# Gate biases loaded in two halves and weight low parts ahead of the tile tables, in a gated attention and MoE kernel

**Profiler page.** One profiled execution on the slowest core, in us unless ns is written; L12 is line 12 of the kernel. 1 busy time (PEld: TensorE's weight loads), 2 busy tenths in 40 slices (PEclk: granted clock), 3 DMA queues, 4 the chain that ended last, 5 costly groups with the idle time before them and its releaser, 6 DMA issues.

```text
span 387.4 us, 6767 instructions
## 1 busy us (share of the span) xinstructions
PE 324.6 (84%) x1637; PEld 254.1 (66%) x1638; DVE 245.3 (63%) x618; ACT 122.6 (32%) x214; POOL 165.5 (43%) x169
## 2 busy tenths in 40 slices
PE   2977998998998999869238999999999995079896
PEld 2645677676766678758236777777777774057775
DVE  2167568585758166586953677676776768546663
ACT  2446474374335415323130112211122111012221
POOL 4247135034015522176630444444434443677760
PEclk9999999998899669695657999999999999559999
DMA  4590030030004110357877334333343332368882
GB/s 154 182 316 3 0 111 0 2 105 5 1 0 137 37 44 5 105 159 263 265 245 211 122 122 143 139 123 122 122 147 137 122 122 88 99 195 242 249 238 83
DMA packets 33610, 48.08 MB, mean 124 GB/s; under 512 B 3372, under 2 KB 23224, under 8 KB 33592
## 3 DMA queue, kind: packets, MB, share of 16 engines
q1 hardware_dynamic: 22336, 23.61, 19.8%
q0 software_dynamic: 4096, 12.59, 10.6%
q10 hardware_dynamic: 7160, 11.67, 8.0%
HBM read 30.29 MB, written 17.56 MB: 124 GB/s over the span
## 4 chain that ended last, share of the span: by engine, by line
PE 58%; DVE 12%; DMA 10%; issue 9%; POOL 5%; ACT 3%; SPq 1%; POOLq 1%; ACTq 1%; DVEq 0%
PE ps L1460 25%; PE ps L1265 6%; PE ps L1295 6%; PE ps L1323 4%; PE ps L1279 3%; POOL w_rows L564 3%; PE ps L1250 3%; DMA w_rows<-in_L_ffn_b 3%; PE ps L1495 2%; DMA x_all<-in_x 2%; DMA w_rows<-routed_g,result_id 2%; PE ps L1164 2%; PE ps L1450 2%; PE ps L1345 2%; DVE xm L809 2%
## 5 line engine op out<-in xcount | busy, mean ns | idle before, releaser
L1460 PE MATMUL ps<-w_parts,xs_hi 128*128 x312 | 95.9, 411 | 1.7 <-DVE xs_lo L1074 1.7
L546 POOL TENSOR_TENSOR qo_t<-qo_t,sig 128x512 f32<-128x512 f32 x39 | 50.4, 1292 | 79.3 <-ACT sig L744 79.3
L1460 PEld LDWEIGHTS ps<-w_parts,xs_hi 128*128 128x128 f32 x312 | 55.0, 191 | 15.2 <-issue 6.1
L744 ACT ACTIVATE sig<-sig 128x512 f32<-128x512 f32 x39 | 24.7, 632 | 103.2 <-DVE sig L1084 101.2
L1460 PE MATMUL ps<-w_parts,xs_lo 128*128 x156 | 49.1, 396 | 0.0
L1084 DVE TENSOR_TENSOR sig<-ps,w_rows 128x512 f32<-128x512 f32 x39 | 27.0, 692 | 23.4 <-POOL qo_t L546 20.0
L564 POOL DMA_INDIRECT w_rows<-routed_g,result_id x32 | 35.5, 1108 | 12.5 <-issue 8.8
L493 POOL TENSOR_TENSOR w_parts<-work_lo,w_parts 128x512 fp32r<-128x512 f32 x16 | 20.7, 1297 | 36.2 <-ACT work_lo L637 36.2
L1460 PEld LDWEIGHTS ps<-w_parts,xs_lo 128*128 128x128 f32 x156 | 29.7, 190 | 6.6
L817 DVE TENSOR_REDUCE row_max<-ps 128x8 f32<-128x512 f32 x32 | 21.9, 685 | 15.8 <-PE ps L1265 15.8
L1495 PE MATMUL ps<-fwo_t,sig 128*128 128x256 f32 x128 | 31.9, 396 | 0.0
(11 more groups left out here) (174 smaller groups left out, 560.3 us busy)
## 6 DMA issues: line engine op xcount, KB each, us to landing
routed_g<-qo_t ACTq DMA_DIRECT2D x39, 256.0 KB, 2.2
w_rows<-in_L_ffn_W SPq DMA_DIRECT2D x8, 1024.0 KB, 5.9
bo_b<-routed_x SPq DMA_DIRECT2D x20, 128.0 KB, 2.0
v_blk<-routed_x SPq DMA_DIRECT2D x19, 128.0 KB, 2.0
x_all<-in_x SPq DMA_DIRECT2D x4, 512.0 KB, 8.5
b_linear<-in_L_ffn_b SPq DMA_DIRECT2D x4, 512.0 KB, 4.7
w_rows<-in_L_ffn_b SPq DMA_DIRECT2D x1, 2048.0 KB, 9.8
out<-qo_t SPq DMA_DIRECT2D x16, 128.0 KB, 3.5
```

The lines of the kernel that those rows point to most:

```text
L546: nc.gpsimd.tensor_tensor(hidden[:, s], hidden[:, s], sig[:, s], ALU.mult).then_inc(hidden_ready, 1)
L744: nc.scalar.activation(sig[:, s], sig[:, s], ACT.Sigmoid).then_inc(sig_ready, 1)
L1460: last = nc.tensor.matmul(bank, xpart[:, s, d], wpart[:, bass.ds(e, 1), d, w].rearrange("p o n -> p (o n)"), start=(k == 0 and d == 0), st ...
```

**Old kernel.**

- time, median of 3: 391.58 us (389.28 to 393.14)
- span of the profiled execution: 387.4 us
- TensorE busy: 324.6 us (84%)
- VectorE, GpSimd, ScalarE busy: 245.3, 165.5, 122.6 us
- tables done on VectorE (L1051): 192.31 + 0.24 us
- last scatter issued, first token load issued: 197.45, 200.07 us
- first tokens transposed for the loop (L1450): 202.45 us
- product that precedes the third tile's transpose: ends at 210.64 us
- granted clock 193.00:202.40, 202.40:208.00, 208.00:213.60: 0.50, 0.50, 0.99

**Reference program.**

```python
x = x + tanh(g_xattn) * xattn(layernorm(x), ctx, ctx, ...)
# ffn, on h = layernorm(x):
gate_scores = softmax(h @ Wg.T); topk_val, topk_idx = top_k(gate_scores, 2)
topk_val = topk_val / (topk_val.sum(-1, keepdims=True) + 1e-9)
comb = (one_hot(topk_idx, 8) * topk_val[..., None]).sum(-2)
for e in range(8):
    y = h @ W1[e].T + b1[e]          # 1024 columns: linear half, gate half
    a, b = split(y, 2)
    out += ((a * sigmoid(b)) @ Wo.T + bo) * comb[..., e:e+1]
x = x + tanh(g_ffn) * out
```

**Change tried.** The one 2 MB load of the gate biases becomes two of 1 MB, experts 0 to 3 and 4 to 7. SyncE issues the first when 28 of the 32 weight groups have been transposed (the first row buffer is then free), ahead of its pads, and the second behind its pads, when all 32 have been. Both now stand ahead of the first token loads. On VectorE the low parts of the last eight groups stand between the pad table and the tile tables; they stood behind them. On ScalarE the high parts of the last four groups stand ahead of its four pads; they stood behind.

```diff
--- before.py
+++ after.py
@@ -67,6 +67,9 @@
 ROUTED = (TOP_K * TOKENS + EXPERTS * (P - 1)) // P
 
 TABLE_PADS, TABLES = 1, 3
+
+
+B1_LOADS = 6
 
 
 SLOTS2 = 2
@@ -370,11 +373,15 @@
             load_b1(b1_linear, 0, 4, 2)
 
 
+            sp.wait_ge(w1_turned, ALL_GROUPS - GROUPS)
+            load_b1(b1_gate, 1, 0, EXPERTS // 2)
             sp.wait_ge(tables_ready, TABLE_PADS)
             sp.wait_ge(zeros_ready, 1)
             for e in range(EXPERTS // 2):
                 row = sp.value_load(pad_row_id[0:1, e:e + 1], min_val=0, max_val=EXPERTS * REGION - P)
                 sp.dma_start(routed_x[bass.ds(row, P)], zeros).then_inc(padded, 16)
+            sp.wait_ge(w1_turned, ALL_GROUPS)
+            load_b1(b1_gate, 1, EXPERTS // 2, EXPERTS // 2)
             sp.wait_ge(padded, EXPERTS * 16)
             sp.wait_ge(tables_ready, TABLES)
 
@@ -389,8 +396,6 @@
             for i in range(2):
                 sp.dma_start(xs[i], routed_x[bass.ds(first_rows[i], P)]).then_inc(xs_loaded[i], 16)
 
-            sp.wait_ge(w1_turned, ALL_GROUPS)
-            load_b1(b1_gate, 1, 0, EXPERTS)
             with sp.Fori(0, (ROUTED - 3) // 2) as r:
                 for s in range(2):
 
@@ -729,15 +734,14 @@
             router_exp(3)
             late_parts(3)
             late_parts(4)
-            late_parts(5)
+            for n in range(5, 8):
+                late_parts(n)
 
             act.wait_ge(tables_ready, TABLE_PADS)
             act.wait_ge(zeros_ready, 1)
             for e in range(EXPERTS // 2, EXPERTS):
                 row = act.value_load(pad_row_id[0:1, e:e + 1], min_val=0, max_val=EXPERTS * REGION - P)
                 act.dma_start(routed_x[bass.ds(row, P)], zeros).then_inc(padded, 16)
-            for n in range(6, 8):
-                late_parts(n)
 
             def gate(i, s):
                 act.wait_ge(gate_biased, i + 1 + SLOTS2)
@@ -1020,6 +1024,8 @@
             linked()
             link(nc.vector.tensor_reduce(n_tiles[:], fill, AX_X, ALU.add))
             nc.vector.tensor_copy(pad_row_id[:], pad_row[:]).then_inc(tables_ready, 1)
+            for n in range(4, 8):
+                late_rests(n)
             linked()
             link(nc.vector.tensor_tensor(base_mul, lower_expert[:], n_tiles[:].unsqueeze(1).to_broadcast([P, EXPERTS, EXPERTS]), ALU.mult))
             linked()
@@ -1049,9 +1055,6 @@
             link(nc.vector.scalar_tensor_tensor(tile_row, tile_base, float(P), tile_expert, ALU.mult, ALU.add))
             linked()
             nc.vector.tensor_copy(tile_row_id, tile_row).then_inc(tables_ready, 1)
-
-            for n in range(4, 8):
-                late_rests(n)
 
             link(nc.vector.scalar_tensor_tensor(region_shift[:], base[:], float(P), region_start[:], ALU.mult, ALU.subtract))
             linked()
@@ -1077,7 +1080,7 @@
 
                 e = dve.value_load(tile_expert_id[0:1, bass.ds(i, 1)], min_val=0, max_val=EXPERTS - 1)
 
-                dve.wait_ge(b1_loaded, 5 * 16)
+                dve.wait_ge(b1_loaded, B1_LOADS * 16)
                 dve.wait_ge(b_done, i + 1)
 
                 dve.wait_ge(hidden_ready, i + 1)
```

**Estimate beforehand.** The prediction took the hand-over's chain of waits, last scatter, first token loads, then gate biases, as the bound. +3.0 - 1.1 gave about +1.9 us, 391.6 becoming 393.4; it predicted 393.2 us, range 389.3 to 396.5.

**Effect.** Change in run time: +1.3%.

The changed kernel took 394.88 us (393.38 to 397.28, 4 runs) against 390.82 us (389.28 to 393.14, 4 runs) for the kernel before: ratio 1.0126, 95% interval 1.0081 to 1.0171. It is slower by 4.1 us by the medians, and by 4.9 us (3.2 to 6.7 us) by the ratio and its interval. The profiled execution of the changed kernel has a span of 394.0 us, 6.6 us more than the 387.4 us of before; as single executions vary by some microseconds, the spans serve to find the place, and the medians and the ratio to give the size.

A forecast was written before the change was run, and what follows sets the result against it.

The forecast's parts named there:

- The main one: Hand-over to the expert loop: both bias halves ahead of the first token load make the first tokens land 3 us later.
- the scatters slow down under the biases: Setup's token scatters: the condition for a result slower by over 1%, chance 0.22; no size given.
- The gain: Start of the expert loop: with biases already there, the third tile's gate product starts about 212.5 instead of 213.60, worth 1.1 us.
- the tables cost nothing: VectorE in setup: low parts push the tables from 192.55 to about 198.4, ahead of the scatter's landing at 199.86; no cost.
- the landing of what the token loads wait for: Before the first token load: scatter lands at 199.86, ScalarE's pads near 201.5; first tokens near 205.5, 3 us later.

**Why the time landed in the range although the path to it was mis-sized.**

The forecast was 393.2 us with a range of 389.3 to 396.5 us, mildly slower; measured were 394.88 us against 390.82 us. The direction was right, the size was not: the sum gave +1.9 us, and the kernel is 4.1 us slower by the medians and 4.9 us by the ratio. (391.6 and 1.9 make 393.5 us; the sum was written as 393.4 and the forecast as 393.2 us.) Two of the sum's terms held. The main one, 3.0 us until the first tokens are transposed, was less than half of what was measured, 6.5 us (202.45 to 208.99 us). That the time still fell into the range is in good part luck: the range was 7.2 us wide on account of the spread of executions (3.9 us over three of the kernel before), and a delay twice as long fitted into it. The forecast gave a chance of 0.22 to more than 1% slower, on the condition that the scatters slow down under the biases. That is the case that came: the ratio is 1.26%, and the last eight scatters took a median of 5.8 us to land instead of 3.2 us. It was named, but it was not in the sum.

**The main cause of the outcome** is that the 2 MB of gate biases now run ahead of the first token loads of the expert loop, in a stretch in which the DMA engines had little time to spare. In the kernel before, the DMA engines were busy for 0.80 of the 12.83 us between VectorE's last place cast (which gives the last scatters their rows) and the issue of the first token load, 10.3 us of all 16 engines. With both halves early they were 17.0 us; with the early halves alone, and the orders of VectorE and ScalarE as before, 0.97 of 17.63 us, 17.1 us, and that kernel was 0.79% slower (0.38 to 1.20%) than before. The added 6.8 us of transfer found 2.6 us of spare time, and 12.83 us became 17.63 us. With the new orders of VectorE and ScalarE as well, the changed kernel's stretch is 20.49 us. Putting only the second half back behind the first token loads took the transfers to 13.1 us and the stretch to 16.83 us.

**The gain was forecast at 1.1 us and came**, at 1.44 us. In the kernel before, the first gate addition had waited for the biases until 211.18 us, and the third tile's token load had been queued behind them. From the first tokens' transpose to the third gate addition the changed kernel took 13.06 us instead of 14.50 us, 1.44 us less; the three other kernels with early biases took 12.68 to 12.85 us.

**That the tables cost nothing was right.** VectorE's low parts of the weights moved ahead of the tile tables, and the tables were done at 197.95 us (forecast 198.4), 7.4 us before the last pad landed.

**The step that failed is the landing of what the token loads wait for.** The forecast took 3.0 us for the delay of the first tokens' transpose: the biases in single file on SyncE's own queue until about 205 us with the token loads in line behind them, the scatters landing as before at 199.86 us, and ScalarE's pads (the zero rows behind each expert's last row) issued near 198.6 us and landed near 201.5 us, early enough to cost nothing. In the trace the token loads were not held up in that line: the first was not issued before 206.71 us, because SyncE waited for the last pad. It was issued at 198.67 us as foreseen, but took 6.70 us to land, at 205.37 us. It is on another queue than the biases, and in the kernel with the new orders of VectorE and ScalarE but the biases behind the first token loads it took 1.73 us. The scatters, on a third queue, were slowed as well: with the early halves alone the last one took 7.19 us instead of 2.41 us. So the biases delayed transfers on three queues, and not only what was queued behind them. The Trainium skill, in "DMA: Bandwidth & Descriptors", section "Issuing engines are not separate DMA queues", says that transfers started by ScalarE, SyncE or GpSimd run on the same 16 DMA engines and interleave; these landings agree with it.

**A second, smaller step was not in the sum:** SyncE's two reads of the row table, which say where the first two tiles' tokens lie. They stood behind the wait for the pads, and were free as long as the scatters ended last. Once the last pad did, they came after it, 1.34 us from 205.37 to the token load at 206.71 us. In the kernel with the new orders but late biases, moving them ahead of that wait shortened the stretch by 1.29 us (14.57 to 13.28 us). In time this is not separated: with the reads behind the wait that kernel was 0.23% slower than before (-0.23 to 0.68%) and in a second launch 0.42% (0.02 to 0.82%), with them ahead of it 0.09% faster (0.58% faster to 0.39% slower). In the changed kernel the same move shut the gap but gained only 0.29 us of the stretch and nothing in time.

The parts sum as far as the runs can tell: the early halves alone add 4.80 us to the stretch, the new orders alone 1.74 us, both together 7.66 us. The 1.1 us above their sum fits the two acting on each other: late pads land among the biases, and ScalarE, which reads each pad's row ahead of its store, took 0.69 to 0.96 us for each of the last three reads instead of 0.29 to 0.37 us, so that the last pad was issued 12.45 instead of 11.50 us after the place cast. How the 1.1 us divide was not isolated. Of the 7.66 us, 1.44 us came back behind the stretch, which leaves 6.2 us in the two profiled executions. That is more than the 4.1 us of the medians, but within the 3.2 to 6.7 us that the ratio's interval allows; no run narrows it further.

**What to carry to other kernels.**

Before a bulk load is moved ahead of a hand-over that waits for small transfers, take the DMA share of that stretch times its length, add the load's own engine time, and compare with the length. Here 10.3 us and 6.8 us stood against 12.83 us, an excess of 4.2 us, and the early halves alone lengthened the stretch by 4.80 us; small stores and scatters on the other queues were delayed with it. Here the excess was only a lower bound: in the changed kernel, where the last pad was issued late among the biases, the stretch grew to 20.49 us with 3.5 us of it unused. A transfer that is late but hides most of its time under compute (here 1.4 us were exposed) can be cheaper than one that is early and in the way. And when the order around a joint wait is changed, look at what the waiting engine does behind each wait: work that hid under the last one surfaces when another becomes last.

**What the runs showed of the hardware that was not expected.**

- Transfers of 128 KB on ScalarE's queue landed in a median of 2.0 us with no gate biases beside them (the kernel with the new orders of VectorE and ScalarE but late biases) and 6.0 us with both halves on SyncE's queue (changed kernel), though the halves are on another queue.
- ScalarE's reads of the pads' rows slowed down as well: behind the first pad each took 0.28 to 0.51 us in the kernels with late pads and late biases, and 0.55 to 1.23 us in those with late pads and one or both halves beside them.
- The engine time of the transfers in the stretch hardly depended on their order: 17.0, 17.1 and 17.0 us in the three kernels with 2 MB early, 10.1 to 10.3 us in the kernels with none, and 13.1 us with the first half early. That puts 1 MB of biases at about 3.4 us of all 16 engines, an estimate from these differences (half of 17.0 - 10.3), whereas the 2 MB load took 9.84 us to land when it was issued behind the token loads, or 4.9 us per MB.
